# A transformer block on one core: the stretch from the last scores to the second shared slice dealt out anew

**Profile.** One profiled execution on the slowest core, in us unless ns is written; L12 is line 12 of the kernel. 1 busy time (PEld: TensorE's weight loads), 2 busy tenths in 40 slices (PEclk: granted clock), 3 DMA queues, 4 the chain that ended last, 5 costly groups with the idle time before them and its releaser, 6 DMA issues.

```text
span 1728.9 us, 25992 instructions
## 1 busy us (share of the span) xinstructions
PE 1687.9 (98%) x8605; PEld 1435.3 (83%) x8605; DVE 1055.5 (61%) x1801; ACT 664.6 (38%) x1325; POOL 778.1 (45%) x570
## 2 busy tenths in 40 slices
PE   6999999999999999999999999998999999999998
PEld 4888888888898888988888888876667888888886
DVE  7567776676767677677667676776553333333345
ACT  4544444444544446444454454445521111111111
POOL 4475455655655557545565565538330220220200
PEclk8999999999999999999999999998989999999999
DMA  7663544445444757354444544464100010000002
GB/s 280 202 164 92 146 112 124 109 117 136 113 112 122 222 142 207 96 141 114 127 109 111 139 108 115 101 170 138 49 37 1 37 37 0 36 36 0 0 0 97
DMA packets 82290, 181.71 MB, mean 105 GB/s; under 512 B 18961, under 2 KB 18985, under 8 KB 81470
## 3 DMA queue, kind: packets, MB, share of 16 engines
q1 hardware_dynamic: 82238, 181.04, 38.4%
HBM read 69.81 MB, written 10.50 MB: 46 GB/s over the span
## 4 chain that ended last, share of the span: by engine, by line
PE 91%; DVE 3%; POOL 2%; DMA 1%; SPq 1%; ACT 1%; issue 1%; DVEq 0%; POOLq 0%
PE ps_x L1537 20%; PE ps_x L1539 20%; PE ps_x L1538 20%; PE ps_s L1611 11%; PE ps_s L1537 6%; PE ps_s L1538 6%; PE ps_s L1539 6%; POOL pT_lo L634 1%; DMA wmod_b<-w_mod 1%; SPq L401 1%; PE ps_s L1574 0%; PE ps_x L1839 0%; DMA pT_lo<-turned 0%; DVE hid_lo L1366 0%; DVE acc L1152 0%
## 5 line engine op out<-in xcount | busy, mean ns | idle before, releaser
L634 POOL TENSOR_TENSOR pT_lo<-pT_lo,pT_hi 128x512 fp32r<-128x512 f32 (+2 forms) x320 | 368.1, 1189 | 288.0 <-ACT pT_hi L801 288.0
L795 ACT ACTIVATE probs<-ps_s,nmax 128x1024 f32<-128x1024 f32 (+7 forms) x256 | 189.6, 741 | 338.7 <-DVE nmax L1128 334.2
L1138 DVE STREAM_TRANSPOSE turned<-probs 128x1024 f32<-128x1024 f32 (+7 forms) x256 | 191.7, 763 | 19.9 <-ACT probs L795 18.9
L1537 PE MATMUL ps_x<-hT_hi,wqk_hi 128*128 128x512 f32 x512 | 201.1, 393 | 0.8 <-POOL wqk_lo L608 0.8
L1539 PE MATMUL ps_x<-hT_hi,wqk_lo 128*128 128x512 f32 x512 | 200.2, 391 | 0.0
L1538 PE MATMUL ps_x<-hT_lo,wqk_hi 128*128 128x512 f32 x512 | 200.0, 391 | 0.0
L1128 DVE TENSOR_REDUCE nmax<-ps_s 128x1 f32<-128x1024 f32 (+7 forms) x256 | 194.0, 758 | 8.7
L1152 DVE SCALAR_TENSOR_TENSOR acc<-ps_x,rinv,acc 128x512 f32<-128x512 f32 x256 | 177.7, 736 | 1.2 <-DMA acc<-x_in 0.9
L801 ACT ACTIVATE pT_hi<-pT_lo 128x512 fp32r<-128x512 f32 (+2 forms) x320 | 159.6, 577 | 40.4 <-DMA pT_lo<-turned 40.4
L1360 DVE SCALAR_TENSOR_TENSOR hid<-ps_s,bgu,hid 128x512 f32<-128x512 f32 x48 | 36.0, 751 | 223.2 <-PE ps_s L1539 223.2
L596 POOL TENSOR_TENSOR w_gd_hi<-wf_land,ones 128x2048 fp32r<-128x2048 f32 x7 | 25.2, 3601 | 311.8 <-PE ps_x L1539 311.7
(11 more groups left out here) (184 smaller groups left out, 4025.9 us busy)
## 6 DMA issues: line engine op xcount, KB each, us to landing
pT_lo<-turned SPq DMA_DIRECT2D x512, 128.0 KB, 2.3
pT_lo<-turned SPq DMA_DIRECT2D x512, 64.0 KB, 2.0
wqk_raw<-w_attn SPq DMA_DIRECT2D x32, 512.0 KB, 3.7
wf_land<-w_routed SPq DMA_DIRECT2D x6, 1538.0 KB
wv_raw<-w_attn SPq DMA_DIRECT2D x16, 512.0 KB, 4.7
wo_raw<-w_attn SPq DMA_DIRECT2D x32, 256.0 KB, 3.2
wmod_b<-w_mod SPq DMA_DIRECT2D x4, 1024.0 KB, 10.4
out<-F_b SPq DMA_DIRECT2D x3, 1024.0 KB, 4.4
```

Source lines behind the costliest of these rows:

```text
L634: nc.gpsimd.tensor_tensor(p_part(pT_lo, g, part), p_part(pT_lo, g, part).bitcast(F32), p_part(pT_hi, g, part).bitcast(F32), ALU.subtract). ...
L795: nc_act.activation(probs_tile(i).rearrange("p (a n) -> p a n", n=n), score_tile(i), ACT.Exp, bias=nmax[:, i:i + 1], accum_out=rsum[:, par ...
L1138: v.transpose(turned[g][:, :, 0:i + 1, i % TPG, :].rearrange("p c j i -> p j c i"), probs_tile(i).rearrange("p (j c k) -> p j c k", c=4, k ...
L1537: mm(out, stat[0], mov[0], start=first, stop=False)
```

**Timings so far.**

| | before |
|---|---|
| median of 3 runs | 1732.14 us (1729.0 to 1734.88) |
| profiled execution | 1730.64 us, span 1728.9 us |
| TensorE busy | 1687.9 us, 98% |
| VectorE, GpSimd, ScalarE busy | 1055.5, 778.1, 664.6 us |
| chain that ended last, by engine | PE 91%, DVE 3%, POOL 2%, DMA 1%, queue 1%, ACT 1%, issue 1% |
| mean granted clock of TensorE | 0.986 |

**Task.**

```python
mod = (silu(c) @ wmod).reshape(2, 6, 1, -1)            # sa, ca, ga, sb, cb, gb
h = layernorm(x) * (1 + ca) + sa                        # x: 2 x 1024 x 512
x = x + ga * attention(h)                               # 16 heads of 128, causal
h = layernorm(x) * (1 + cb) + sb
gate = h @ Wg + bg                                      # 8 experts
w = softmax of the 6 largest gates, the first 6 columns # mixture
share = silu(h @ Ws_up + bs_up) @ Ws_down + bs_down     # 2 slices of 256
routed = sum_n w[n] * ((silu(h @ Wgate[n] + bgate[n]) * (h @ Wup[n] + bup[n])) @ Wdown[n] + bdown[n])
out = x + gb * (share + routed)
```

**Patch.** The last turn is no longer a `slot`: on each engine its work is written out, mixed with the turn before's values (`z30`, `o30`), the second layer norm of batch row 0, the first shared slice and the last values (`z31`, `o31`). The rows of batch row 0 and the first shared weights are loaded ahead into buffers of their own; GpSimd, no longer ScalarE, normalises those rows. The last values' probabilities are moved in two halves, each behind a point of its own. The router's four groups get a bank each, and the mixture's steps are spread between other VectorE work. GpSimd begins the first routed weights only when the low halves of the hidden rows of two groups of the second shared slice are made. A filler buffer's size is rounded so that what lies behind it starts on other addresses, and the bias operands are widened from 21 to 128 partitions, filled with zeros. TensorE's part, with the two small changes:

```diff
+        REST = -(-WF * 4 // 32) * 8
-        sb("v_rest", [P, 4 * HC * D - WF], F32)
+        sb("v_rest", [P, 4 * HC * D - REST], F32)
         F_of[1] = sb("F_b1", [P, QT, D], F32)
         h2[1] = [sb(f"h2_{part}1", [P, DC, S], F32R) for part in ("hi", "lo")]
-        wT = sb("wT", [3 * NB, TG, W], F32R)
+        wT = sb("wT", [P, TG, W], F32R)
-        bd = sb("bd", [3 * NB, D], F32R)
+        bd = sb("bd", [P, D], F32R)
...
# queue
+            sp.wait_ge(bank_filled, first_of(ATT - 2, 0) + PLACE[0]["v3"] + 1)
+            sp.dma_start(xb0[:, :, :], tiles(x2_dram, TG_ORDER[0])).then_inc(xb_loaded[0], 16)
+            sp.dma_start(ws_up[:, 0, :], w_shared_up[0]).then_inc(ws_loaded[0], 16)
+            sp.wait_ge(bank_filled, SLOT_31 + 1)
+            sp.dma_start(xb1[:, :, :], tiles(x2_dram, TG_ORDER[1])).then_inc(xb_loaded[1], 16)
+            sp.dma_start(ws_down[:, 0, :], w_shared_down[0]).then_inc(ws_loaded[1], 16)
+            sp.wait_ge(bank_filled, SLOT_31 + 2)
+            move_probs(ATT - 1, 1)
             load_wo(ATT - 1, H - 1)
...
# GpSimd
+            split_probs(ATT - 2, 0, (0, 1))
+            pool.wait_ge(xb_loaded[0], 16)
+            apply(TG, xb0)
+            split_probs(ATT - 2, 0, (2, 3))
+            pool.wait_ge(xb_loaded[1], 16)
+            apply(TG + 1, xb1)
             pool.wait_ge(score_done, QT * ATT)
+            for k, raw in enumerate((ws_up, ws_down)):
+                pool.wait_ge(ws_loaded[k], 16)
+                hi, lo = (w[:, k:k + 1, :] for w in w_gd[0])
+                round_to(hi, raw[:, :, :]).then_inc(ws_rounded, 1)
+                pool.wait_ge(ws_rounded, k + 1)
+                nc.gpsimd.tensor_tensor(lo, raw[:, :, :], hi.bitcast(F32), ALU.subtract) \
+                  .then_inc((ws_up_split, gd_split)[k], 1)
+            split_probs(ATT - 1, 1)
             split_wo(ATT - 1, SLOT_32)
-            split_probs(ATT - 1, 1)
             split_probs(ATT - 1, 0)
...
+            pool.wait_ge(hid_lo_done, HC * (TG + 2))
             with pool.Fori(0, NR // 2) as it:
...
# TensorE
-            slot(ATT - 1, 1, has_next=False)
-            normalised2_T(0, range(DC))
-            first_gates(0)
-            first_gates(1)
-            values(ATT - 1, 1, 1, ps_x[SLOT_32 % 4][:, :])
-            values(ATT - 1, 1, 0, ps_x[(SLOT_32 + 1) % 4][:, :])
-            for k in range(QT):
-                out_proj((TPG + k) % QT, ps_x[n % 4][:, :])
-            down_first(0)
-            router(0)
-            router(1)
-            normalised2_T(2, range(DC))
-            down_first(1)
-            first_gates(2)
-            router(2)
-            first_gates(3)
-            router(3)
-            down_first(2)
+            S(7, 6)
+            project(U31, SLOT_31, Q0, ps_x[SLOT_31 % 4][:, :])
+            z30(1, 0)
+            S(5, 4)
+            z30(1, 1, 2)
+            S(3)
+            z30(1, 3, 4, 5)
+            S(2)
+            z30(0, 0)
+            S(1, 0)
+            z30(0, 1, 2, 3)
+            XT(0, 0)
+            o30(4)
...
+            G(0, 0)
+            z31(1, 0, 1, 2)
+            G(0, 1)
+            z31(1, 3, 4, 5)
+            G(1, 0)
+            o31(4, 5)
+            z31(0, 0, 1, 2, 3)
+            o31(6)
+            G(1, 1)
+            o31(7, 0, 1, 2, 3)
+            DN(0, 0, 1, 2)
+            router(0)
+            XT(2, 0, 1, 2)
+            router(1)
+            DN(0, 3)
+            XT(2, 3)
+            DN(1, 0, 1)
+            XT(3, 0)
+            DN(1, 2)
+            XT(3, 1, 2, 3)
+            DN(1, 3)
+            G(2, 0)
+            router(2)
+            G(2, 1)
+            G(3, 0)
+            router(3)
+            DN(2, 0, 1)
+            G(3, 1)
+            gates_back()
+            DN(2, 2, 3)
```

More of the change, by code:

```diff
@@ L197, in block_kernel @@
         S_BANKS = [ps_s[:, k, :] for k in range(4)]
-        LN2_BANKS = [S_BANKS, [S_BANKS[1], S_BANKS[3]]]
+        FIRST_GU = [[S_BANKS[pos % 2 + 2 * c] for c in range(2)] for pos in range(TG)]
         SCORE_BANK = [3, 2, 1, 0, 2, 0, 2, 0]
@@ L237, in block_kernel @@
         SLOT_32 = SLOT_31 + len(OUT_31)
-        BANKS_ALL = SLOT_32 + 10
+        LAST = {name: SLOT_32 + k for k, name in enumerate("z1 o4 o5 z0 o6 o7 o0 o1 o2 o3".split())}
+        BANKS_ALL = SLOT_32 + len(LAST)
         ps_e = [ps_x[(BANKS_ALL + k) % 4] for k in range(4)]
@@ L327, in block_kernel @@
         wr_split = sem("wr_split")
-        ws_loaded = sem("ws_loaded")
+        ws_loaded = [sem(f"ws_loaded{k}") for k in range(2)]
+        ws_rounded = sem("ws_rounded")
+        ws_up_split = sem("ws_up_split")
         wf_loaded = sem("wf_loaded")
@@ L524, in _ @@
             slot(ATT - 2, wo_head=H - 2)
-            load_wo(ATT - 1, H - 1)
[L527 to L537, removed]
+            sp.wait_ge(bank_filled, first_of(ATT - 2, 0) + PLACE[0]["v3"] + 1)
[6 more added lines that the diff above has]
+            move_probs(ATT - 1, 1)
+            load_wo(ATT - 1, H - 1)
+            sp.wait_ge(bank_filled, SLOT_31 + 3)
+            move_probs(ATT - 1, 0)
             sp.dma_start(g_row[:, :, :], rows_dram[2].rearrange("(o b) d -> o b d", o=1).to_broadcast([P, B, D])) \
@@ L629, in split_wo, with split_probs @@
                                         ALU.subtract).then_inc(wo_split, 1)
-            def split_probs(U, g):
+            def split_probs(U, g, parts=None):
                 for k, part in enumerate(P_PARTS[g]):
+                    if parts is not None and k not in parts:
+                        continue
                     pool.wait_ge(p_hi_done, NPP * U + (0 if g else len(P_PARTS[1])) + k + 1)
@@ L927, in _, with EX, R, A @@
             slot(ATT - 2, 0)
-            slot(ATT - 1, 1, has_next=False)
-            def normalise(pos, chunks):
-                tg = TG_ORDER[pos]
-                layer_norm_out(TG + pos, h2[tg // NG][0], (tg % NG) * W, LN2_BANKS[min(pos, 1)], 2, tg // NG, chunks)
+            LN = TG
+            def EX(*tiles_of):
+                for i in tiles_of:
+                    softmax_exp(ATT - 1, 1, i)
+            def R(U, g, *parts):
+                p_round(U, g, parts)
+            def A(pos, *chunks):
+                for dc in chunks:
+                    affine(LN + pos, dc, S_BANKS[dc], 2, TG_ORDER[pos] // NG)
+            def HI(pos, dc):
+                act.wait_ge(ln_affine, DC * (LN + pos) + dc + 1)
+                tg = TG_ORDER[pos]
+                nc_act.activation(h2[tg // NG][0][:, dc, (tg % NG) * W:(tg % NG + 1) * W], S_BANKS[dc], ACT.Copy) \
+                      .then_inc(ln_hi, 1)
+            def Z(n, g):
+                z_round(n, g, ps_x[n % 4][:, :])
+            def X(pos, *tiles_of):
+                if 0 in tiles_of:
+                    act.wait_ge(lnT_done, DC * (LN + 2))
+                    act.wait_ge(gd_split, 1)
+                g = TG_ORDER[pos] % NG
+                layer_norm_apply(LN + pos, acc[:, TPG * g:TPG * (g + 1)], xn2[pos], tiles_of)
             def silu(step, c, bias, first=False):
@@ L938, in silu, with hidden_hi @@
                     act.wait_ge(hid_lo_done, HC * step - HC + c + 1)
-                nc_act.activation(hid[:, c, :], ps_gu[c][0], ACT.Silu, bias=bias(c)).then_inc(silu_done, 1)
-            def hidden_hi(step, tg, shared=False):
-                for c in range(HC):
+                bank = FIRST_GU[step][c] if isinstance(step, int) and step < TG else ps_gu[c][0]
+                nc_act.activation(hid[:, c, :], bank, ACT.Silu, bias=bias(c)).then_inc(silu_done, 1)
+            def hidden_hi(step, tg, shared=False, chunks=range(HC)):
+                for c in chunks:
                     if shared:
@@ L951, in copy_gateT @@
                 act.wait_ge(router_done, pos + 1)
-                nc_act.activation(gateT[:, TG_ORDER[pos], :], ps_e[pos % 2][0:E, :], ACT.Identity, bias=br[:, 0:1]) \
+                nc_act.activation(gateT[:, TG_ORDER[pos], :], ps_e[pos][0:E, :], ACT.Identity, bias=br[:, 0:1]) \
                       .then_inc(gateT_ready, 1)
-            def silu_shared(pos):
-                for c in range(HC):
-                    silu(pos, c, lambda c: bsu[:, 0, c:c + 1], first=(pos == 0))
-            act.wait_ge(small_loaded, 16 * 3)
@@ L960, in _ @@
[L960 to L979, removed]
+            def G(pos, c):
+                silu(pos, c, lambda c: bsu[:, 0, c:c + 1], first=(pos == 0))
@@ new lines, in HH @@
+            def HH(pos, c):
+                hidden_hi(pos, pos % 2, shared=True, chunks=(c,))
+            EX(7)
+            R(ATT - 2, 0, 0, 1, 2)
+            EX(6)
+            proj_round(SLOT_31, Q0, ps_x[SLOT_31 % 4][:, :])
+            EX(5, 4)
+            Z(SLOT_31 + 1, 1)
+            R(ATT - 2, 0, 3)
+            EX(3, 2)
+            Z(SLOT_31 + 2, 0)
+            EX(1, 0)
+            act.wait_ge(bank_emptied, COLS_34 + 1)
+            act.wait_ge(small_loaded, 16 * 3)
+            A(0, 0)
@@ new lines, in _ @@
+            HI(0, 0)
+            A(0, 1, 2)
+            HI(0, 2)
```

(286 more changed lines are left out.)

251 lines of the change are left out of this document (131 added, 120 removed).

**Predicted.** TensorE was taken to bound the kernel nearly everywhere except in the rewritten stretch. From 1732 us, 18 us for waits and low clock and 3 us for addresses were taken off, giving 1711 us, range 1701 to 1724.

**After the run.** Run time went down by 2.2%.

| | before | after |
|---|---|---|
| median | 1731.98 us (1729.0 to 1734.88, 4 runs) | 1693.68 us (1692.65 to 1694.27, 4 runs) |
| ratio to before | | 0.9778, 95% interval 0.9761 to 0.9796 |
| profiled execution, span | 1730.64, 1728.9 us | 1694.2, 1692.5 us |
| last turn's first exponential to first routed hidden row | 181.14 us | 146.94 us |
| first to last routed hidden row (48 of them) | 384.98 us | 380.71 us |

The kernel is 38.3 us faster. The last two lines of the table are differences of start times in the two traces. They put 34.2 us into the rewritten stretch and 4.3 us into the routed slices behind it, whose order of work is the same in both kernels. The two traces as a whole are 36.4 us apart, because what lies ahead of the stretch took 2.2 us longer in the trace after; the stretch begins between 1145.3 and 1148.0 us in the traces of this document, whichever kernel it is.

What follows compares the result with a forecast made beforehand.

Steps and rivals of the forecast that it cites:

- the share of the waits that comes back: Rewritten stretch: two thirds of 28 us of TensorE idle time and low clock come back, 18 us; some waits stay.
- the wider biases: Bias products with operands widened to 128 partitions: whatever they bring was counted as nothing.
- the addresses: Routed slices: new addresses may cure 4.85 against 4.69 us waits in every other pair of groups; 3.8 us, counted about 3.
- What was to be had: Four windows of the rewritten stretch: 16.1 us of TensorE idle time and 11.7 us of low clock, some 28 us together.
- The wait near 1270 us: Worst wait: two VectorE subtractions took 7.18 us beside GpSimd's 4.88 us weight splitting; GpSimd now begins that afterwards.
- The other side: Rewritten stretch: GpSimd delivers the last probabilities late, TensorE halts in one piece, the clock falls, 1740 us; slower given 0.08.

**Why the prediction was right in its direction and wrong in its size.**

It forecast 1711 us with a range of 1701 to 1724; the kernel takes 1693.7. The gains that it named came about, but three terms of its sum were too small: the share of the waits that comes back (9 to 10 us short), the wider biases, put at nothing (4 to 6 us), and the addresses (1 to 3 us). The reason that it gave for the first of them did not hold.

The main cause of the outcome is that TensorE hardly stands still any more between the last scores and the second shared slice, and so no longer runs at its lower clock behind its halts. In four windows of that stretch its idle time fell from 16.1 to 2.3 us, and the granted clock, between 0.79 and 0.94 in the mean before, is 1.00. That is about 27 of the 34.2 us by which the stretch is shorter; the wider biases and the new addresses give the rest of it. Two parts of the change take the halts away. The new order of work, with its early loads, the router's banks and the normalising on GpSimd, is worth about 18 us: with the change's three small parts alone (pacing, addresses, biases) put into the kernel before it took 1711.9 us, with 15.9 us of halts left in the order before, and a clock of 0.94 there. The pacing of GpSimd is worth about 10 more: put alone into the kernel before, it brought 1721.2 us.

**What was to be had.** The prediction read 16.1 us of idle time and 11.7 us of low clock from four windows, 28 us. The reading was sound and a little short: the window behind those four had a clock of 0.93 too, another 29.91 x 0.07 = 2.1 us.

```profile
1290.00:1320.00 30.00, 29.91 (x108) 20.67 (x107) 10.30 (x16) 4.83 (x8) 0.00 (x0) 0.93 0.00 0
```

Of this, 13.8 us of idle time went, and of the 34.2 us some 12.9 are left for the clock when the idle time, 5.8 us for the biases and 1.7 us for the addresses are taken off, near the 13.8 us of low clock that the five windows show.

**"I expect two thirds of the 28 us back, 18 us."** This is the step that failed most. Nearly all came back. The reason given was that GpSimd has normalising added ahead of the last probabilities, so that some waits stay. GpSimd did become the engine that sets the pace, from 1143 to 1176 us, but the wait that it leaves is 1.07 us long. TensorE by then has transposes, output projections and up products of rows that don't depend on it. And the normalising was no burden but a part of the gain: given back to ScalarE, with nothing else changed, it cost 5.9 us, as TensorE waited 2.88 us in one piece for the rows and its clock was 0.66 around that. A discount on a sum of waits should have been worked out wait by wait: how long the last probabilities take on GpSimd, against the products that TensorE now has ahead of them.

**The wait near 1270 us.** The prediction laid it on GpSimd's splitting beside two small VectorE subtractions. One line that paces GpSimd, in the kernel before and with nothing else, took the pair from 7.18 to 1.29 us, the wait of 2.79 us away, and the clock of that window from 0.79 to 1.00. It gave 11.4 us in the trace and 9.6 us by the medians. The Trainium skill, SBUF — State Buffer, section "SBUF: two separate sides", says that VectorE, in an operation with two operands in SBUF, and a GpSimd operation that reads SBUF lock a shared pair of ports against each other for a whole instruction. The trace agrees: one subtraction that takes 0.69 us alone was 5.03 us long and ended 0.5 us behind the end of GpSimd's operation of 4.88 us, and the one ahead of it, 2.23 us long, ended as far behind the GpSimd operation before that.

**"What the wider bias products bring I count as nothing."** This step failed too, and no reason stood behind it: the narrow operands put back alone cost 4.1 us by the medians and 5.8 us by the trace. A product over 21 partitions among products over 128 costs 0.42 us more, part of it at the products next to it. The trace of before had shown it, with 496 ns for such a product in the median against 389 ns for its neighbours, although both stream 512 columns. The Trainium skill, TensorEngine Tiling (Array Packing), section "Key Properties", says that a change of tiling mode drains TensorE. The trace agrees as far as the cost lies at the change: with the narrow operands put back, the steps into, out of and just behind a lone narrow product are 0.10, 0.20 and 0.11 us longer than the usual 0.23, and where several narrow ones follow one another only the first step between them is longer than with wide ones. That 21 partitions count as such a mode is not shown by a run.

**The addresses.** The prediction expected that new start addresses, behind the resized filler buffer, make every other pair of groups in the routed slices as fast as the rest. That was right in kind and too small: 3.8 us were worked out and 3 counted, and 4.3 us came from the routed slices; the old filler size put back alone cost 6.0 us, 1.7 of them in the stretch ahead, which has such products too.

**The other side**, GpSimd delivering the last probabilities so late that TensorE halts in one long piece, did not come about: the wait for them is 1.07 us, and the clock stays at 1.00. The early loads are not what held it off: with the first rows and the first shared up weights issued 4.5 us later the time was 1693.2 us, the same.

What stays open is how the 18 us of the new order divide between TensorE's, VectorE's and ScalarE's lists. Two parts of it were measured, the normalising on GpSimd (5.9 us) and the first early load (nothing); the lists hang together by their semaphores, and the others were not tried apart.

**What to carry to other kernels.**

Price a short halt of TensorE with the low clock behind it: here a wait of 2.8 us cost 10 to 11. Not every halt has such a price: the kernel after keeps one of 1.3 us and one of 1.1 us at a clock of 1.00. When an order is rewritten to fill halts, work out for each halt whether independent products now stand ahead of what it waited for, instead of taking a share of the sum. Compare equal products of different groups in a trace, at the same clock: a few nanoseconds in each, or a narrow product among wide ones, is time that an address or zero-filled partitions can give back.

**What the runs showed of the hardware.**

- The start address of rows that TensorE streams sets its pace: behind a filler declared 4 numbers (16 bytes) longer, products of 128 x 512 in fp32r follow each other in 233 instead of 227 ns, at a clock of 1.00. Which property of the address counts is not shown.
- A product over 21 partitions costs 0.42 us more between products over 128 than the same product with its operands filled with zeros to 128 partitions (0.68 us for three starts against 1.10).
- A VectorE subtraction of two operands in SBUF took 5.03 us beside a GpSimd operation of 4.88 us, whose end it outlived by 0.5 us, and 0.69 us without one.
